# The last stage of a four-stage transformer kernel: straight code, a DMA that transposes, and work moved between engines

### What is the reference?

```python
def act_quant(x):
    scale = 127.0 / jnp.clip(jnp.max(jnp.abs(x), axis=-1, keepdims=True), 1e-05)
    return jnp.clip(jnp.round(x * scale), -128, 127) / scale

def _L1_ffn_ref(x, w1, conv_w, conv_b, w2):       # w1 (512,128), w2 (128,512)
    h = bit_linear(x, w1)                         # act_quant(x) @ ternary(w1).T
    h = depthwise_conv1d(h.transpose(0, 2, 1), conv_w, conv_b)   # 3 taps along the sequence
    h = h.transpose(0, 2, 1)
    h = jax.nn.silu(h)
    return bit_linear(h, w2)                      # act_quant(h) @ ternary(w2).T

x = x + jnp.tanh(g_ffn[1]) * _L1_ffn_ref(_layernorm(x, axis=-1), ...)
```

### Which lines change?

All loops are gone: every step is written out, so that tile numbers in waits and addresses are constants. In the last stage ScalarE makes the bf16 integers from GpSimd's scaled activations (it adds the negative constant, and the cut at 127 is left out), a DMA issued by SyncE transposes them from SBUF to SBUF, and TensorE's output matmuls wait for that DMA; VectorE's operation, TensorE's four bf16 transposes and ScalarE's copy out of PSUM are gone. The factor of the output (sc_l) is written by VectorE instead of ScalarE. In the layer norm of this stage, GpSimd's factors take three operations instead of four. The constant and its column, and the identity matrix that isn't used any longer, are left out of the diff below, as is the tensor ln_nm.

```diff
--- before.py
+++ after.py
...
@@ -194,10 +192,11 @@
             eb_mult eb_v eb_added y_mm y_v
             x_max h_max sc_v sc_ready sc_late sc_set q1_done xq_ready xq_tr xhi_copied xlo_done
             conv_mm hpre_done silu_done q2_ready
-            q2_int q2_tr q2_copied out_mm x_out""".split()
+            q2_int out_mm x_out""".split()
         s = {n: sem(n) for n in names}
         x_in = [sem(f"x_in{i}") for i in range(2)]
         ctx_ld = [sem(f"ctx_ld{i}") for i in range(2)]
+        q2t_in = [sem(f"q2t_in{i}") for i in range(2)]
         stored = sem("stored")
         def wait(eng, name, value):
@@ -217,14 +216,13 @@
             for t in range(first, last + 1):
                 step(t, t % mod, lambda k: 0 <= t + k < T)
-        def run_tiles(eng, step, lead, lag, lo=2, T=T, first=None, before=(), body=2, mod=2):
+        def run_tiles(eng, step, lead, lag, lo=2, T=T, first=None, before=(), mod=2):
             before = dict(before)
-            n = (T - lead - lo) // body
             def straight(first, end):
                 for t in range(first, end):
@@ -233,16 +231,11 @@
                     step(t, t % mod, lambda k: 0 <= t + k < T)
             straight(-lead if first is None else first, lo)
-            if lo in before:
-                before[lo]()
-            with eng.Fori(0, n) as i:
-                for k in range(body):
-                    step(i * body + (lo + k), (lo + k) % mod, lambda k: True)
-            straight(lo + body * n, T + lag)
-
-
-
-        TILES8 = dict(body=8, mod=8, lo=8)
+            straight(lo, T + lag)
+
+
+
+        TILES8 = dict(mod=8, lo=8)
         def x_tile(t):
             return x_all[:, bass.ds(t * D, D)]
@@ -262,23 +255,20 @@
             dve.bn_aggr(ln_mv[:, par, :], ln_st[:, par, :]).then_inc(s["ln_mv"], 1)
-        LN_STEPS = 4
+        LN_STEPS = 3
         def ln_rstd(pool, t, par):
-
-            m = LN_STEPS * t
-
-            def step(out, a, b, op):
-                pool.tensor_tensor(out, a, b, op).then_inc(s["ln_ready"], 1)
             wait(pool, "ln_mv", t + 1)
             wait(pool, "xn_ready", t - 1)
-            step(ln_ve[:, par, :], ln_mv[:, par, 1:2], const[:, C_EPS:C_EPS + 1], ALU.add)
-            step(ln_nm[:, par, :], ln_mv[:, par, 0:1], const[:, C_NEG:C_NEG + 1], ALU.mult)
-            wait(pool, "ln_ready", m + 2)
-            step(ln_rs[:, par, :], ln_ve[:, par, :], const[:, C_POW:C_POW + 1], ALU.pow)
-            wait(pool, "ln_ready", m + 3)
-            step(ln_nr[:, par, :], ln_nm[:, par, :], ln_rs[:, par, :], ALU.mult)
+            pool.tensor_tensor(ln_ve[:, par, :], ln_mv[:, par, 1:2], const[:, C_EPS:C_EPS + 1], ALU.add)\
+                .then_inc(s["ln_ready"], 1)
+            wait(pool, "ln_ready", LN_STEPS * t + 1)
+            pool.tensor_tensor(ln_rs[:, par, :], ln_ve[:, par, :], const[:, C_POW:C_POW + 1], ALU.pow)\
+                .then_inc(s["ln_ready"], 1)
+            wait(pool, "ln_ready", LN_STEPS * t + 2)
+            pool.tensor_scalar(ln_nr[:, par, :], ln_mv[:, par, 0:1], ln_rs[:, par, :], -1.0, ALU.mult, ALU.mult)\
+                .then_inc(s["ln_ready"], 1)
         def ln_apply(act, t, par, free, free_at):
@@ -290,6 +280,10 @@
         def group_loads(f, gpar):
             return 2 * f + 16 - 8 * gpar
+
+        def q2t_loads(t, par):
+
+            return 8 * t + 16 - 8 * par
         def shifted(taps, par, k):
@@ -364,11 +358,20 @@
             run_tiles(sp, attention1, 2, 0, T=NG)
-            def store(t, par, has):
-                wait(sp, "x_out", t + 1)
-                sp.dma_start(out[bass.ds(t, 1)].rearrange("o p d -> p (o d)"), x_tile(t)).then_inc(stored, 16)
-
-            run_tiles(sp, store, 0, 0)
+            def ffn(t, par, has):
+                if has(0):
+
+                    in_registers(sp, t + 1, t - 1)
+                    sp.wait_ge(s["const_in"], 16)
+                    wait(sp, "q2_int", t + 1)
+                    wait(sp, "out_mm", t - 1)
+                    sp.dma_start_transpose(q2t[:, par, :].rearrange("p (c n) -> p c n", c=FC), q2b[:, par, :])\
+                        .then_inc(q2t_in[par], 16)
+                if has(-2):
+                    wait(sp, "x_out", t - 1)
+                    sp.dma_start(out[bass.ds(t - 2, 1)].rearrange("o p d -> p (o d)"), x_tile(t - 2)).then_inc(stored, 16)
+
+            lead_in(ffn, 0, T + 1)
             sp.wait_ge(stored, 16 * T)
@@ -576,7 +579,7 @@
             lead_in(ffn, -4, -3)
             tap_lower()
-            run_tiles(pool, ffn, 4, 2, lo=4, first=-2, body=4)
+            lead_in(ffn, -2, T + 1)
         @block.scalar
@@ -808,26 +811,24 @@
                 act.activation(x_t[:, par, :], bank[FRONT][:, 0:P], ACT.Copy)
                 act.activation(shifted(tap_hi, par, 1), bank[FRONT][:, 0:P], ACT.Copy).then_inc(s["xhi_copied"], 1)
-            def late_scale(t, par):
-                wait(act, "sc_v", t + 5)
-                wait(act, "x_out", t - 1)
-                act.activation(sc_l[:, par:par + 1], sc_i[:, 1 - par, 1:2], ACT.Copy, scale=f_s[:, 6:7])\
-                    .then_inc(s["sc_late"], 1)
+            def integers(t, par):
+
+                wait(act, "q2_ready", t + 1)
+                if not isinstance(t, int) or t >= 2:
+                    act.wait_ge(q2t_in[par], q2t_loads(t - 2, par))
+                act.activation(q2b[:, par, :], q2[:, par, :], ACT.Identity, bias=const[:, C_NRND:C_NRND + 1])\
+                    .then_inc(s["q2_int"], 1)
             def ffn(t, par, has):
                 if has(-1):
                     silu(t - 1, 1 - par)
                 if has(2):
                     quantise(t + 2, par)
-                if has(-4):
-                    wait(act, "q2_tr", t - 3)
-                    wait(act, "out_mm", t - 5)
-                    act.activation(q2t[:, par, :], bank[PT], ACT.Copy).then_inc(s["q2_copied"], 1)
-                if has(-3):
-                    late_scale(t - 3, 1 - par)
                 if has(4):
                     ln_apply(act, t + 4, par, "q1_done", t + 3)
+                if has(-2):
+                    integers(t - 2, par)
                 if has(2):
                     copy_xq(t + 2, par)
@@ -869,7 +870,7 @@
                 T - 4: lambda: (clear_edges(), normalise_tile(1)), T - 3: lambda: (quantise(0, 0), normalise_tile(2)),
                 T - 2: lambda: (quantise(1, 1), normalise_tile(3)), T - 1: copy_w2}, **TILES8)
             attention1_tail()
-            run_tiles(act, ffn, 5, 5, lo=6, first=2, body=4)
+            lead_in(ffn, 2, T + 4)
         @block.vector
@@ -888,7 +889,6 @@
             first_stats(1)
             dve.wait_ge(s["const_in"], 16)
             dve.tensor_copy(ident16[:], const[:, C_ID2:C_ID2 + P]).then_inc(s["ident16_done"], 1)
-            dve.tensor_copy(eye16[:], ident).then_inc(s["ident16_done"], 1)
             dve.wait_ge(s["vb_set"], 1)
             dve.wait_ge(s["k_ready"], G)
             for h in range(JH):
@@ -1217,17 +1217,15 @@
                 o = 1 - par
                 scales = has(3) or has(-1)
-                if has(-3):
-
-                    wait(dve, "q2_ready", t - 2)
-                    wait(dve, "q2_tr", t - 4)
-                    dve.tensor_scalar(q2b[:, o, :], q2[:, o, :], ROUND, 127.0, ALU.subtract, ALU.min)\
-                        .then_inc(s["q2_int"], 1)
                 if has(-5):
                     wait(dve, "out_mm", t - 4)
                     wait(dve, "sc_late", t - 4)
                     dve.scalar_tensor_tensor(out=x_tile(t - 5), in0=bank[6][:, 0:P], scalar=sc_l[:, o:o + 1],
                                              in1=x_tile(t - 5), op0=ALU.mult, op1=ALU.add).then_inc(s["x_out"], 1)
+                if has(-3):
+                    wait(dve, "x_out", t - 4)
+                    dve.tensor_scalar(sc_l[:, o:o + 1], sc_i[:, par, 1:2], f_s[:, 6:7], None, ALU.mult)\
+                        .then_inc(s["sc_late"], 1)
                 if has(5):
                     ln_stats(dve, t + 5, o)
                 if has(3):
@@ -1284,7 +1282,7 @@
                 T - 4: lambda: lead_in(ffn, -3, -3), T - 3: lambda: lead_in(ffn, -2, -2),
                 T - 2: lambda: lead_in(ffn, -1, -1)}, **TILES8)
             attention1_tail()
-            run_tiles(dve, ffn, 5, 5, lo=6, first=2, body=4)
+            lead_in(ffn, 2, T + 4)
         @block.tensor
@@ -1601,19 +1599,12 @@
                 if has(2):
                     transpose_xq(t + 2, par)
                 if has(-4):
-                    wait(pe, "q2_copied", t - 3)
+                    pe.wait_ge(q2t_in[par], q2t_loads(t - 4, par))
                     wait(pe, "x_out", t - 4)
                     for c in range(FC):
                         last = pe.matmul(bank[6][:, 0:P], q2t[:, par, c * P:(c + 1) * P], f_w2t[:, c, :],
                                          start=(c == 0), stop=(c == FC - 1))
                     last.then_inc(s["out_mm"], 1)
-                if has(-3):
-                    wait(pe, "q2_int", t - 2)
```

(18 more changed lines are left out.)

### What did one profiled run look like?

One profiled execution on the slowest core, in us unless ns is written; L12 is line 12 of the kernel. 1 busy time (PEld: TensorE's weight loads), 2 busy tenths in 40 slices (PEclk: granted clock), 3 DMA queues, 4 the chain that ended last, 5 costly groups with the idle time before them and its releaser, 6 DMA issues. The chain is left out here.

```text
span 975.9 us, 36779 instructions
## 1 busy us (share of the span) xinstructions
PE 939.5 (96%) x11854; PEld 743.1 (76%) x11854; DVE 825.3 (85%) x2349; ACT 746.1 (76%) x1709; POOL 589.0 (60%) x1232
## 2 busy tenths in 40 slices
PE   6999999999989999999899999999999999999997
PEld 4777777777879999998877777776777677777775
DVE  7888888899878888888787888888887788888896
ACT  5877778788877777776657777777778878888885
POOL 6555554545436555656886545545454388888884
PEclk9999999999999999999999999999999999999998
DMA  3501111000000000000001000000000000000001
GB/s 112 181 25 43 29 35 43 21 21 12 13 2 1 0 0 0 0 0 1 2 11 25 13 12 21 11 21 11 21 11 2 2 12 22 22 24 22 22 22 31
DMA packets 19360, 21.49 MB, mean 22 GB/s; under 512 B 3552, under 2 KB 12000, under 8 KB 19296
## 3 DMA queue, kind: packets, MB, share of 16 engines
q1 hardware_dynamic: 19296, 20.68, 7.0%
HBM read 16.48 MB, written 4.19 MB: 21 GB/s over the span
## 5 line engine op out<-in xcount | busy, mean ns | idle before, releaser
L948 DVE TENSOR_REDUCE smax<-score 128x16 f32<-128x1024 f32 x128 | 156.6, 1224 | 61.1 <-PE score L1372 45.9
L1318 PEld LDWEIGHTS bank<-vb,prob_t 128*64 128x64 f32 x4096 | 130.2, 138 | 50.8 <-issue 38.0
L957 DVE TENSOR_TENSOR prob<-score,smax 128x512 f32<-128x512 f32 x256 | 164.8, 685 | 1.3
L600 ACT ACTIVATE prob_t<-bank 128x512 f32<-128x512 f32 x256 | 139.0, 595 | 18.4 <-PE bank L1293 6.0
L595 ACT ACTIVATE prob<-prob 128x512 f32<-128x512 f32 x256 | 147.5, 631 | 4.5 <-DVE prob L957 4.5
L1318 PE MATMUL bank<-vb,prob_t 128*64 128x18 f32 x4096 | 142.5, 212 | 0.9
L1293 PE MATMUL bank<-const,prob 128*128 128x128 f32 x1024 | 132.9, 273 | 0.7 <-DVE x_all L1058 0.7
L412 POOL TENSOR_SCALAR kj<-k_sb,const 128x512 f32<-128x512 f32 x124 | 85.5, 697 | 75.1 <-issue 40.7
L606 ACT ACTIVATE o_t<-bank,b_col 128x128 f32<-128x128 f32 x128 | 48.8, 381 | 94.0 <-PE bank L1293 93.7
L1293 PEld LDWEIGHTS bank<-const,prob 128*128 128x128 f32 x1024 | 115.6, 140 | 1.6 <-DVE x_all L1058 1.1
L673 ACT ACTIVATE eb_t<-eb,gwt 128x128 f32<-128x128 f32 x256 | 81.2, 390 | 41.0 <-POOL eb_acc L453 24.6
(11 more groups left out here) (162 smaller groups left out, 2356.9 us busy)
## 6 DMA issues: line engine op xcount, KB each, us to landing
ctx_t<-in_ctx SPq DMA_DIRECT2D x32, 256.0 KB, 2.6
x_all<-in_x SPq DMA_DIRECT2D x16, 256.0 KB, 3.0
out_x<-x_all SPq DMA_DIRECT2D x64, 64.0 KB, 1.5
ew<-in_ew SPq DMA_DIRECT2D x2, 512.0 KB, 6.1
f_cw<-in_f_cw SPq DMA_DIRECT2D x1, 768.0 KB, 7.4
w_t<-in_w_attn SPq DMA_DIRECT2D x2, 256.0 KB, 4.1
f_w<-in_f_w SPq DMA_DIRECT2D x2, 256.0 KB, 6.7
eb<-in_L_ffn_eb SPq DMA_DIRECT2D x1, 256.0 KB, 6.5
```

The lines of the kernel that those rows point to most:

```text
L600: act.activation(prob_t[:, 4 * half:4 * half + 4, :].rearrange("p i q -> p (i q)"), bank[(PT, PT2)[half]], ACT.Copy).then_inc(s["p_copied" ...
L948: dve.tensor_reduce(smax[:].rearrange("p (r h) -> p r h", r=RH), sc, AX.X, ALU.max).then_inc(s["smax_done"], 1)
L957: dve.tensor_tensor(prob[:, par, half * 512:(half + 1) * 512].rearrange("p (r h k) -> p r h k", r=2, k=S), sc[:, g], m.unsqueeze(3).to_bro ...
L1318: last = pe.matmul(bank[OV][q, i * 2 * VW:(i + 1) * 2 * VW], prob_t[:, i, q], vb[:, k // G, v0 + b * NPAIR + i, :, :].rearrange("p h v -> ...
```

### How fast was the old version?

| | |
|---|---|
| median of 3 executions | 976.72 us (976.52 to 977.28) |
| the profiled execution's own time | 977.75 us |
| its span in the profile | 975.9 us |
| busy, share of the span: PE / DVE / ACT / POOL | 96% / 85% / 76% / 60% |
| granted TensorE clock, mean | 0.994 |
| bytes moved by DMA | 21.49 MB, of which instructions 0.81 MB |

### What was predicted before the run?

GpSimd's order of work was taken to set the last stage's pace, TensorE close behind, VectorE as well. Terms of 0.15, 0.1 and 0.05 us, 0.30 us x 60 tiles = 18 us, plus 1 us: 976.7 - 19 = 958 us, 80% range 942 to 992.

### Did it help?

Run time went down by 2.2%.

The changed kernel took 954.95 us (952.24 to 956.26, 4 runs), the kernel before beside it 976.62 us: a ratio of 0.9776, 95% interval 0.9756 to 0.9796, 21.7 us less. The profiled execution after was the shortest of the four, 952.24 us with a span of 950.3 us.

The account below looks back on a forecast made before the run.

Parts of the forecast that it names:

- Turns of the loop cost 0.1 us a tile: Last stage: VectorE's issue wait of 0.4 us per turn of four tiles, 0.1 us a tile, removed by unrolling.
- GpSimd sets the pace, and its saved operation brings 0.15 us a tile: Last stage: GpSimd's order of work paces; of its dropped 0.191 us statistics operation, most of 0.15 us per tile arrives.
- Less competition with q2b, 0.05 us a tile: Last stage: GpSimd no longer competing with VectorE's integer conversion q2b gains a further 0.05 us a tile.
- TensorE's four transposes and ScalarE's copy: Last stage: four bf16 transposes and the 0.579 us copy of q2t go away; listed as relief, no term of their own.
- The attention stages, perhaps 1 us: Attention stages: TensorE is nearly always busy there, so unrolling them is worth perhaps 1 us.
- The transposing DMA as the danger: Last stage: at 6.8 us a transfer, two buffers allow a tile each 3.4 us, kernel near 1005 us; slower overall 0.21.

### Why was the prediction right in its total and wrong in its parts?

The prediction was 958 us with a range of 942 to 992; the kernel took 954.95 us against 976.62. The direction and the size hold. The main cause is a pair of things that need each other: the loops are gone, and with them gone the last stage can use the work taken off its engines. Writing out the loops of the old kernel and nothing else gave 966.09 us (11.0 us less); putting the moved work into the old kernel and keeping the loops gave 976.77 us, a ratio of 1.0002 to the old one, nothing; both together gave 955.29 us. So the same relief is worth 10.8 us without loops and nothing with them. Turned round, the loops cost 11.0 us in the old kernel and 21.5 us in the relieved one (976.77 less 955.29), of which some 5 us lie in the attention stages in either. The prediction added loops and relief up as if each had a worth of its own.

Step by step:

- **Turns of the loop cost 0.1 us a tile.** This was read from VectorE's wait of 0.4 us for issue at each turn of four tiles. Right for the old kernel: with the loops written out the tile went from 2.975 to 2.862 us, 0.113 us. But that is all they cost only in that kernel. In the relieved kernel a loop with four tiles in its body costs 0.27 us a tile (2.969 against 2.697), of which about 0.17 us goes away when the body has 26 tiles and turns are rare, and about 0.1 us is left inside the body. In the body the profile shows ScalarE idle for 0.19 us ahead of its normalisation in every tile, a gap of 0.1 us where the code is straight. That register arithmetic for the waits makes this gap was not tried by itself; the chain through which the gaps of the turns undo the relief is not settled either.
- **GpSimd sets the pace, and its saved operation brings 0.15 us a tile, 9 us in all.** Wrong, and the step on which the forecast leaned most. Taking that operation away with the loops written out gave 965.20 us against 966.09, and giving it back to the new kernel 955.29 against 954.95: under 1 us both times, no more than the noise. GpSimd's order was read as the pace because TensorE's weight load waited for its result, 24.7 us in all. But matmuls ran on during most of that wait; the matmuls' own wait for it was 5.2 us. With the loops written out TensorE's matmuls were busy for 129.52 of 130 us while ScalarE waited for TensorE in every tile, so TensorE's 18 matmuls held that kernel and not GpSimd. With its loops, GpSimd's operations had been the largest part of the chain of work that ended last (36% of it from 800 to 930 us, TensorE's matmuls 23%); without them 87% is TensorE's matmuls. The forecast took the pace of the kernel with loops over to one without. With the operation gone GpSimd waited 0.16 us a tile for VectorE's mean and variance instead: in such a ring, to relieve one engine alone yields nothing. The saving was also smaller than read, since the last of the three operations now does two things: 0.267 us, against 0.190 us for the last of four, so GpSimd had 0.11 us a tile less to do and not 0.19.
- **Less competition with q2b, 0.05 us a tile.** Right in kind, perhaps too small. Beside VectorE's 0.43 us conversion of 128x512 floats to bf16, GpSimd's operation lasts 0.2 us longer: its ln_nr took 359 ns on average with the conversion on VectorE and 190 ns without, its lower tap half 0.63 us where the two met and 0.41 us where not. With the transposing DMA already in place, moving the conversion to ScalarE and the late scale to VectorE took the tile from 2.769 to 2.697 us and the kernel from 961.11 to 955.29 us. How much of it is the stretch and how much VectorE's own 0.43 us less 0.21 us was not separated. The Trainium skill's page "SBUF — State Buffer", section "SBUF: two separate sides", says that VectorE in its faster modes and GpSimd hold one shared pair of ports by turns, the other fully blocked. The trace agrees: ln_nr, 0.19 us long by itself and begun 0.08 us after the conversion, ended 0.04 us after the conversion's end, and the tap half, begun 0.07 us after it, ended 0.27 us after its end.
- **TensorE's four transposes and ScalarE's copy.** The prediction named them as removed and gave them no term. With the loops written out, transposing by DMA and keeping everything else took the kernel from 966.09 to 961.11 us and the tile from 2.862 to 2.769 us. That is a gain of about 5.0 us that stood in no term of the sum. It fits that TensorE held that kernel: its four transposes take 0.22 us of each tile in the order of its matmuls, while ScalarE, which made the copy, was waiting for TensorE in every tile.
- **The attention stages, perhaps 1 us.** Too small: the first attention stage lost 3.7 us and the second 1.2 us with the loops written out, in every profile of either form. TensorE was busy for 236.1 of 240 us in the first of them (20 to 260 us) with loops and for 238.0 without, so being nearly always busy did not mean that nothing was left to gain.
- **The transposing DMA as the danger.** It was to take 6.8 us or more to hurt. It landed 2.4 us after its issue began, 1.19 us of issue in it, well inside the two tiles (5.4 us) that the pipeline leaves it. It costs only at the end, where the last tiles have no work behind them: there TensorE waited 1.8 and 1.3 us for it. The chain of waits of the changed kernel (start us, us, what) runs through it:

```profile
942.94 1.19 SPq L368
...
944.86 2.41 DMA q2t<-q2b
947.27 0.05 issue
947.32 0.62 PE bank L1605 x4
```

VectorE's last operation ended 8.0 us behind the start of its last sum in the new kernel, 7.3 us in the old one: 0.7 us given back.

That the sum came out near is luck: its errors had both signs. 9 us of the statistics that never came stand against about 5 us of the DMA, some 3 us too little for the conversion, and 4 us of the attention stages.

### What carries over to other kernels?

Where four engines in a ring are each over 80% busy, do not add up what is taken off each: one relief alone can move the wait to a neighbour, and runs that take away one part at a time and two together tell what pays. A long wait of TensorE's weight load (24.7 us here) does not say that the matmuls wait (5.2 us). In such a ring look first for what stops all engines together, such as the turn of a loop; it can hide the whole gain of moving work, here 10.8 us. A lengthened operation beside another engine's (0.41 us here, 0.63 us there, same shape) is worth a look before its own work is counted.

### What did the hardware show that was not expected?

- A long loop body makes the turn dear: with four tiles in the body VectorE stood for 0.5 us at a turn, with 26 tiles for 3.55 us, and the turn cost 7.3 us in all, some 1.3 us of it because TensorE, after 2.5 us without a matmul, was granted a clock of 0.51 (1.2 GHz instead of 2.4) for 2.9 us. The Trainium skill's page "Runtime: NRT & Kernel Launch", section "Instruction fetch mechanics", says that a taken branch to code outside the two blocks at hand waits for that code to be fetched. The runs agree as far as they go: between 800 and 930 us the instruction queues moved nothing with four tiles in the body and 0.21 MB with 26.
- Straight code, 32,338 instructions run, fetched 1.54 and 0.52 MB on the two instruction queues instead of 0.57 and 0.24 MB, and VectorE's waits for issue in the last stage are 0.6 us in all.
- A DMA that transposes 128x512 bf16 from SBUF to SBUF landed 2.4 us (median of 64) and at most 3.9 us after its issue began, beside the stores of the results (1.8 us instead of 1.5 us).
